# Causal scores over 32 rows, pooled scores over 64 rows in a ring of three banks, and a new order of calls on all engines

### Which function is being tuned?

```python
# causal attention, 16 heads of 16: q, k, v = x @ Wq, x @ Wk, x @ Wv
s = (q . k) * rel_emb[clip(|i - j|, 0, 16)], future keys masked
x = x + softmax(s / 4) @ v @ Wo + bo
# cross attention on ctx, 16 heads of 16, three levels of pooling of the keys (128, 64, 32 keys)
for level in 0, 1, 2:
    out += mha(x, mean of 2**level neighbouring keys and values)   # softmax(q . k / 4) @ v
```

### Which lines change?

- **Causal scores.** `by_head` (2048 columns per sequence) gives way to `a_km` (512 columns per sequence): keys are spread only over the two heads of a pair, and each product takes 32 rows (one pair) of queries and of keys. Each sequence has four banks of its own. All scores of a sequence are issued in one call, with one semaphore at the end, and a bank holds two pairs of heads that belong to two different groups of four.
- **Subtraction of the maxima.** For `t` = 0 GpSimd subtracts the maxima and ScalarE takes one exponential over 128 x 512; for `t` = 1 it stays a bias of VectorE's and four exponentials over 128 x 128.
- **Pooled scores.** `km` has 512 columns for each (sequence, half of the features) in place of 1024; each product takes 64 rows; the two products of a call go to successive banks of a ring of three (1, 2, 7).
- **Banks.** The work of this part is given other banks; later sublayers keep theirs.
- **Order.** The calls of all engines are put in another order in all sublayers but inside the experts' loop; the router's product comes ahead of `gate_up(0)`; 16 warm-up products in place of 10 at the start, 4 more after the first transposes.

```diff
-        km = carve(late, 0, T, H0, P)
+        km = carve(late, 0, T, DC, HC // 2, P)
-        by_head = carve(work_1, 8192, T, H0, P)
+        a_km = carve(work_1, 8192, T, DC, 2, P)
...
         def own(t):
-            return 6 + t
-        S_BANK = (4, 5)
-        PT_BANK = (0, 1)
-        O_BANK = ((6, 3), (7, 2))
+            return 4 * t
+        S_BANK = (1, 2, 7)
+        PT_BANK = (5, 6)
+        O_BANK = ((0, 3), (4, 3))
+        VL_BANK = (3, 1)
+        PAIRS = 4
+        def of_pair(r):
+            return slice(r * 2 * HD, (r + 1) * 2 * HD)
+        def a_bank(t, g):
+            return PS[:, 4 * t + g, :]
+        def a_score(t, h):
+            c, r, half = h // HC, h % HC // 2, h % 2
+            return a_bank(t, r)[:, (2 * c + half) * P:(2 * c + half + 1) * P]
+        def by_pool(t, g):
+            return t == 0
...
-            def a_keys_by_head(c):
-                gp.wait_ge(S["ld_const"], 2 * DMA)
-                gp.wait_ge(S["a_kT"], 2)
-                gp.tensor_tensor(by_head[:, 1, c * HC:(c + 1) * HC, :], over(kT[:, 1, c, :], 1, HC),
-                                 over(hmask, 2, P), ALU.mult).then_inc(S["a_kh"], 1)
+            def a_shift(t, g):
+                hs = slice(4 * g, 4 * g + 4)
+                gp.wait_ge(S["a_top"], t * 4 + g + 1)
+                gp.tensor_tensor(sc[:, t, hs, :], sc[:, t, hs, :], over(top[:, t, hs], 2, P), ALU.subtract)\
+                    .then_inc(S["a_shift"], 1)
             def keys_by_head(t, c):
-                gp.tensor_tensor(km[:, t, c * HC:(c + 1) * HC, :], over(kx[:, c, t, :], 1, HC), over(hmask, 2, P),
-                                 ALU.mult).then_inc(S["km"], 1)
+                gp.tensor_tensor(km[:, t, c], over(kx[:, c, t, :], 1, HC // 2), over(quad, 2, P), ALU.mult).then_inc(S["km"], 1)
...
             def a_exp(t, g):
-                act.wait_ge(S["a_low"], t * 4 + g + 1)
-                for h in range(4 * g, 4 * g + 4):
-                    k = act.activation(sc[:, t, h, :], sc[:, t, h, :], ACT.Exp, bias=low[:, t, h:h + 1],
-                                       scale=float(HD) ** -0.5)
+                if by_pool(t, g):
+                    act.wait_ge(S["a_shift"], g + 1)
+                    hs = slice(4 * g, 4 * g + 4)
+                    k = act.activation(sc[:, t, hs, :], sc[:, t, hs, :], ACT.Exp, scale=scale)
+                else:
+                    act.wait_ge(S["a_low"], g + 1)
+                    for h in range(4 * g, 4 * g + 4):
+                        k = act.activation(sc[:, t, h, :], sc[:, t, h, :], ACT.Exp, bias=low[:, t, h:h + 1], scale=scale)
...
-            def a_scores(t, g):
-                if t:
-                    pe.wait_ge(S["a_pT"], g + 1)
-                pe.matmul(PS[:, g, :], ident_r, hide4.rearrange("p h k -> p (h k)"), start=True, stop=False)
-                if t:
-                    m = pe.matmul(PS[:, g, :], qT[:, g // 2, :], by_head[:, t, 4 * g:4 * g + 4, :].rearrange(
-                        "p h k -> p (h k)"), start=False, stop=True)
-                else:
-                    for h in range(4 * g, 4 * g + 4):
-                        m = pe.matmul(PS[:, g, (h % 4) * P:(h % 4 + 1) * P], by_head[:, t, h, :],
-                                      kT[:, t, h // HC, :], start=False, stop=(h % 4 == 3))
+            def a_scores(t):
+                for r in range(PAIRS):
+                    pe.matmul(a_bank(t, r), ident_r, hide4.rearrange("p h k -> p (h k)"), start=True, stop=False)
+                pe.wait_ge(S["a_qT"], t + 1)
+                pe.wait_ge(S["a_kh"], t + 1)
+                for c in range(DC):
+                    for r in range(PAIRS):
+                        m = pe.matmul(a_bank(t, r)[:, c * 2 * P:(c + 1) * 2 * P], a_qT[of_pair(r), t, c, :],
+                                      a_km[of_pair(r), t, c].rearrange("p h k -> p (h k)"), start=False,
+                                      stop=(c == DC - 1))
                 m.then_inc(S["a_s_ps"], 1)
             def a_turn(t, g):
                 pe.wait_ge(S["a_exp"], t * 4 + g + 1)
+                pe.wait_ge(S["a_top"], t * 4 + (3 if g < 2 else 4))
...
-            def x_scores(t, q):
+            def x_scores(t, c):
+                n = t * NQ + 2 * c
...
-                pe.matmul(PS[:, S_BANK[n % 2], :], xq[:, t, c, :],
-                          km[:, t, GQ * q:GQ * (q + 1), :].rearrange("p h k -> p (h k)"), start=True, stop=True)\
-                    .then_inc(S["x_s_ps"], 1)
+                for half in range(2):
+                    lanes = slice(half * P // 2, (half + 1) * P // 2)
+                    pe.matmul(PS[:, S_BANK[(n + half) % 3], :], xq[lanes, t, c, :],
+                              km[lanes, t, c].rearrange("p h k -> p (h k)"), start=True, stop=True)\
+                        .then_inc(S["x_s_ps"], 1)
...
-            keep_warm(10, 0, xq[:, 0, 0, :])
+            keep_warm(16, 0, xq[:, 0, 0, :])
             for t in range(T):
                 ln_T(L_A, t)
+            keep_warm(4, 0, xq[:, 0, 0, :])
+            a_k(0)
+            a_k(1)
+            a_q(0)
+            a_scores(0)
+            a_values(0)
+            a_values(1)
+            a_q(1)
+            a_turn(0,0)
+            a_scores(1)
...
-            gate_up(0)
             pe.wait_ge(S["ln_T"], nth(L_E, T - 1))
...
             m.then_inc(S["r_ps"], 1)
+            gate_up(0)
             gate_up(1)
...
-            def a_split(t, c):
-                dv.tensor_tensor(by_head[:, t, c * HC:(c + 1) * HC, :],
-                                 over(PS[:, own(t), c * P:(c + 1) * P], 1, HC), over(hmask, 2, P), ALU.mult)\
-                    .then_inc(S["a_qh"], 1)
+            def a_split(t):
+                dv.tensor_tensor(a_km[:, t], over(two(PS[:, 4 + t, 0:D]), 2, 2), over(over(par, 1, DC), 3, P), ALU.mult)\
+                    .then_inc(S["a_kh"], 1)
             def a_lowest(t, g):
-                dv.wait_ge(S["a_s_ps"], t * 4 + g + 1)
+                dv.wait_ge(S["a_s_ps"], t + 1)
                 for h in range(4 * g, 4 * g + 4):
-                    k = dv.tensor_tensor_reduce(sc[:, t, h, :], PS[:, g, (h % 4) * P:(h % 4 + 1) * P], nA[:, :], 1.0,
-                                                -BIG, ALU.mult, ALU.max, top[:, t, h:h + 1])
+                    k = dv.tensor_tensor_reduce(sc[:, t, h, :], a_score(t, h), nA[:, :], 1.0, -BIG, ALU.mult, ALU.max,
+                                                top[:, t, h:h + 1])
                 k.then_inc(S["a_top"], 1)
-                dv.wait_ge(S["a_top"], t * 4 + g + 1)
-                dv.tensor_scalar(low[:, t, 4 * g:4 * g + 4], top[:, t, 4 * g:4 * g + 4], -float(HD) ** -0.5, None,
-                                 ALU.mult)\
-                    .then_inc(S["a_low"], 1)
+                if not by_pool(t, g):
+                    dv.wait_ge(S["a_top"], t * 4 + g + 1)
+                    dv.tensor_scalar(low[:, t, 4 * g:4 * g + 4], top[:, t, 4 * g:4 * g + 4], -float(HD) ** -0.5, None,
+                                     ALU.mult).then_inc(S["a_low"], 1)
```

More of the change, by code:

```diff
@@ L57, in _lay @@
     return at
-N_CONST = _lay(CONST_AT, (("ident", P), ("hmask", HC), ("means", 2 * P), ("trim", P), ("tri16", NE * NE), ("ones", P)))
-N_MADE = CONST_AT["hmask"][0]
+N_CONST = _lay(CONST_AT, (("ident", P), ("quad", HC // 2), ("par", 2), ("means", 2 * P), ("trim", P), ("tri16", NE * NE), ("ones", P)))
+N_MADE = CONST_AT["quad"][0]
 N_FIRST = CONST_AT["means"][0]
@@ L148, in row @@
             return rows[:, at:at + n]
-        ident, hmask, means, trim, ones = (const_of(n) for n in ("ident", "hmask", "means", "trim", "ones"))
+        ident, quad, par, means, trim, ones = (const_of(n) for n in ("ident", "quad", "par", "means", "trim", "ones"))
         tri16 = const_of("tri16").rearrange("p (a b) -> p a b", a=NE)
@@ L318, in ln_ps @@
         def ln_ps(layer, t):
-            bank = {L_X: 6, L_E: 6}.get(layer, 4) + t
+            bank = own(t) if layer == L_X else (6 if layer == L_E else 4) + t
             return PS[:, bank, 0:D]
         def own(t):
-            return 6 + t
-        S_BANK = (4, 5)
-        PT_BANK = (0, 1)
-        O_BANK = ((6, 3), (7, 2))
+            return 4 * t
[13 more added lines that the diff above has]
+            return t == 0
         GQ = 4
@@ L471, in dn_low @@
                     .then_inc(S["dn_low"], 1)
-            a_keys_by_head(0)
+            a_shift(0,0)
+            a_shift(0,1)
+            a_shift(0,2)
+            a_shift(0,3)
             bias(L_A,0,"a_bo")
-            a_keys_by_head(1)
             bias(L_A,1,"a_bo")
@@ L478, in _ @@
             keys_by_head(0,1)
+            ln(L_X,0)
+            x_sum_low(0,0)
             keys_by_head(1,0)
[L480 to L482 removed]
             x_shift_low(0,0)
@@ L502, in _ @@
             x_shift_low(1,3)
+            dn_low(0)
+            bias(L_X,0,"x_bo")
+            bias(L_X,1,"x_bo")
+            ln(L_E,0)
             w_low(0)
[L504 to L508, removed]
             dn_low(1)
```

(181 more changed lines are left out.)

147 lines of the change are left out of this document (69 added, 78 removed).

### What does the profiler show before the change?

The page is one execution under the profiler, slowest core; times in us unless marked ns, Lnnn a source line. Parts: engine busy times, 40 slices in busy tenths (PEclk is TensorE's granted clock), DMA queues, the critical chain, the costliest instruction groups (busy, mean ns, idle before and its releaser), DMA issues.

```text
span 183.6 us, 3362 instructions; the slowest of 8 cores (180.2 to 183.6 us)
## 1 busy us (share of the span) xinstructions
PE 166.9 (91%) x1132; PEld 145.8 (79%) x1132; DVE 126.1 (69%) x358; ACT 94.9 (52%) x249; POOL 85.8 (47%) x113
## 2 busy tenths in 40 slices
PE   7599979989899999979899999799996999998773
PEld 7299968768668789959799899699993995997552
DVE  4452883596985957471598599999988397667352
ACT  2101586447478969542833676487533468302510
POOL 3200696050546573491366798699707022043250
PEclk9999999999999999999999999999999999999978
DMA  6799999996000006700000000000000000000001
GB/s 110 195 376 314 343 326 367 315 345 221 10 0 2 4 0 175 302 0 0 0 0 5 0 0 4 0 0 4 2 2 0 0 4 0 0 4 0 0 2 57
DMA packets 4241, 16.00 MB, mean 87 GB/s; under 512 B 1120, under 2 KB 1536, under 8 KB 3200
## 3 DMA queue, kind: packets, MB, share of 16 engines
q1 hardware_dynamic: 3936, 15.72, 26.4%
q10 hardware_dynamic: 288, 0.07, 0.2%
HBM read 15.53 MB, written 0.26 MB: 86 GB/s over the span
## 4 chain that ended last, share of the span: by engine, by line
PE 63%; DVE 14%; POOL 6%; issue 6%; ACT 4%; DMA 4%; SPq 0%; DVEq 0%; POOLq 0%; ACTq 0%
PE PS L884 18%; PE PS L1190 12%; PE PS L1064 6%; DMA on_chip_aw<-aw 4%; PE PS L1218 4%; PE PS L1046 3%; PE PS L1027 3%; DVE on_chip_xn L1427 3%; PE PS L1205 3%; POOL on_chip_halves L465 2%; POOL on_chip_ln_rs L394 2%; DVE on_chip_X L1741 2%; PE PS L1297 2%; PE PS L953 2%; PE PS L896 2%
## 5 line engine op out<-in xcount | busy, mean ns | idle before, releaser
L1190 PE MATMUL PS<-on_chip_halves 128*128 128x256 f32 x258 | 35.4, 287 | 0.3 <-POOL on_chip_halves L465 0.3
L1190 PEld LDWEIGHTS PS<-on_chip_halves 128*128 128x128 f32 x258 | 32.6, 191 | 1.3 <-POOL on_chip_halves L465 0.7
L465 POOL TENSOR_TENSOR on_chip_halves<-on_chip_e_gu,on_chip_halves 128x512 fp32r<-128x512 f32 x16 | 22.0, 1372 | 6.6 <-ACT on_chip_halves L654 6.3
L394 POOL TENSOR_TENSOR on_chip_ln_rs<-on_chip_ln_varsb,on_chip_mhalf 128x1 f32<-128x1 f32 x12 | 7.0, 580 | 27.2 <-DVE on_chip_ln_varsb L1422 27.1
L551 ACT ACTIVATE on_chip_xnT<-PS 128x256 f32<-128x256 f32 x12 | 4.6, 384 | 20.6 <-PE PS L896 20.0
L1741 DVE SCALAR_TENSOR_TENSOR on_chip_X<-PS,on_chip_comb_sb,on_chip_X 128x256 f32<-128x256 f32 x34 | 14.8, 475 | 0.5 <-PE PS L1205 0.2
L575 ACT ACTIVATE on_chip_work<-on_chip_work,on_chip_low 128x128 f32<-128x128 f32 x32 | 10.2, 390 | 8.0 <-DVE on_chip_low L1454 8.0
L1218 PE MATMUL PS<-on_chip_halves 128*128 128x256 f32 x90 | 13.2, 284 | 1.2 <-POOL on_chip_halves L470 1.2
L755 ACT ACTIVATE on_chip_work<-PS 128x256 f32<-128x256 f32 (+1 forms) x22 | 8.3, 379 | 9.1 <-PE PS L1190 8.3
L1218 PEld LDWEIGHTS PS<-on_chip_halves 128*128 128x128 f32 x90 | 11.8, 192 | 1.4 <-POOL on_chip_halves L470 1.4
L1723 DVE TENSOR_TENSOR on_chip_work<-PS,on_chip_work 128x256 f32<-128x256 f32 (+1 forms) x22 | 9.3, 420 | 5.2 <-ACT on_chip_work L755 5.0
(11 more groups left out here) (206 smaller groups left out, 420.7 us busy)
## 6 DMA issues: line engine op xcount, KB each, us to landing
on_chip_e_gu<-e_gu SPq DMA_DIRECT2D x4, 1024.0 KB, 25.1
on_chip_e_dn<-e_dn SPq DMA_DIRECT2D x4, 512.0 KB, 27.4
on_chip_s_gu<-s_gu SPq DMA_DIRECT2D x1, 1408.0 KB, 17.6
on_chip_aw<-aw SPq DMA_DIRECT2D x2, 512.0 KB, 8.3
on_chip_xw<-xw SPq DMA_DIRECT2D x1, 1024.0 KB, 10.9
on_chip_mw<-mw SPq DMA_DIRECT2D x1, 1024.0 KB, 14.6
on_chip_late<-l_vg SPq DMA_DIRECT2D x1, 1024.0 KB, 7.0
on_chip_s_dn<-s_dn SPq DMA_DIRECT2D x1, 768.0 KB, 20.7
```

The costliest lines, as they stand in the source:

```text
L394: gp.tensor_tensor(ln_rs[:, i:i + 1], ln_var[:, i:i + 1], mhalf[:, 0:1], ALU.pow)\
L465: gp.tensor_tensor(half_of(wgu_low[b % NW], b), gate_up_of(b), half_of(wgu_high[b % NW].bitcast(F32), b), ALU.subtract).then_inc(S["w_low" ...
L1190: m = pe.matmul(ps, half_of(w[b % NW], b)[:, g, c, :], x[:, c, :, :].rearrange("p t k -> p (t k)"), start=(i == 0), stop=(i == len(steps) ...
```

### How fast was the old version?

| | before |
|---|---|
| time, median of 3 runs | 184.03 us |
| profiled execution's own time | 185.42 us |
| its span, slowest core | 183.6 us (cores: 180.2 to 183.6) |
| TensorE busy | 166.9 us, 91% |
| TensorE weight loads | 145.8 us, 79% |
| VectorE busy | 126.1 us, 69% |
| ScalarE busy | 94.9 us, 52% |
| GpSimd busy | 85.8 us, 47% |
| chain that ended last | TensorE 63%, VectorE 14%, GpSimd 6%, issue 6%, ScalarE 4%, DMA 4% |

### What happened to the run time?

Faster: a run takes 3.3% less time than it did.

The changed kernel is faster: 178.0 us, worked out as 184.0 times the ratio to the kernel before, 0.967 with a 95% interval of 0.961 to 0.974. The two executions behind that ratio took 178.42 and 177.53 us.

The account below looks back on a forecast made before the run. The prediction took the causal part as a relay with no engine full, and ScalarE as busy 12.02 of 14 us in the pooled part. It summed 6.5 + 1 - 1 = 6.5 us, or 177.5 us, range 172.5 to 182 us.

Parts of the forecast that it names:

- the causal part as a relay that sheds 6.5 us: Until the pooled scores start, no engine is full; the change makes these scores start about 6.5 us earlier.
- the freed scaling: Causal part, sequence 0: the four-column scaling, 6.1 us for 8 where one took 1.82 us, is taken away.
- the single exponentials: Causal part: behind GpSimd's subtractions (3.8 us for four), they let sequence 0's products with the values end at about 25 us.
- the separate banks: Causal part: sequence 1 gets banks of its own, within the 6.5 us; no size of its own.
- side-by-side products for the pooled scores: Pooled part: only if the two halves run side by side in the array do eight products cost 3.4 us less.
- the chain from there to the first pooled scores: From sequence 0's products with the values to the first pooled scores: 12.5 us, keeping its links.
- The stall: Causal part: ScalarE idle 8.0 us for the four-column scaling, read as VectorE held up while GpSimd spreads keys.
- The pooled part, forecast 1 us shorter: ScalarE is busy 12.02 of 14 us, so little of the side-by-side saving reaches the end; about 1 us in all.
- new waits: Second sequence: 1 us taken off the gain for its new waits.
- the ring: Pooled part: with the narrower spreads and the little side-by-side saving that reaches the end, it gives about 1 us.
- The later sublayers: Their new order counts as zero, give or take 1 us.
- The way to the other side: One semaphore and GpSimd's place hold back sequence 0's exponentials, later order loses 2 us: 186 us; chance of slower 0.10.

### Why was the prediction right in its time, and wrong in its cause?

The predicted 177.5 us and the measured 178.0 us agree, and the range held it. The agreement is luck in part: the prediction left out the largest term, made another too large, and expected no loss in the pooled part, where there was one.

**The main cause.** The attention scores run side by side in TensorE's array. The 16 instructions of a sequence's causal scores take 1.07 us over 32 rows each and 3.45 us over all rows; two pooled products take 1.06 us over 64 rows each and 1.72 us over all. That is 2 x 2.38 + 4 x 0.66 = 7.4 us of TensorE, most of it on the path. With causal and pooled products put back over all 128 rows (which adds other heads' rows to the scores), and everything else of the change kept, the mean span of the cores at a mean granted clock of 0.96 or more was 181.3 us, against 180.6 before and 174.8 with the change. In the kernel before, with single products narrowed to 64 rows between others over all rows, a product took 1.05 us in place of 0.86: the narrowing alone saves nothing. The Trainium skill, "TensorE: Matmul & The Clock Gate", section "Part 3: Packing small matmuls — row/col tiling", says that products on different groups of 32 rows run concurrently, and gives a speedup of 3.07 for four of 512 columns; the trace agrees, with 3.45 / 1.07 = 3.2 for 256 columns.

**The step that failed: the causal part as a relay that sheds 6.5 us.** The prediction said that no engine is full there and gave the whole lead at the first pooled scores to the freed scaling, the single exponentials and the separate banks. It weighed side-by-side products for the pooled scores alone and never counted them in the causal part. The lead was 8.1 us (42.8 to 34.7 us). With the causal products alone put back over all rows the kernel was 4.2 us slower: ScalarE's and VectorE's share of the relay cannot start before a sequence's scores, and the second block of scores stands in TensorE's list ahead of the first sequence's products with the values. Without any sharing the pooled scores start at 39.4 us, so the relay, the banks, the warm-ups and the order together give 3.4 us of the lead, about half of what the prediction gave them, and the sharing 4.7 us. They do not fall where the prediction put them either. It had all 6.5 us won by the end of the products with the values of sequence 0: there the lead was 6.1 us with the sharing and 1.4 us without it. And it had the chain from there to the first pooled scores keep its 12.5 us: that stretch fell from 12.75 to 10.8 us, with and without the sharing.

**The stall was read rightly; what it was worth was not tried by itself.** On core 0 before, the scaling of four columns started at 18.97 us and took 1.81 us, beside a spread of keys on GpSimd from 18.85 to 20.75 us; after the change the four that are left take 170 to 171 ns. The normalisation at the start of the second sublayer takes 0.42 us where it took 1.93, at 38.16 us beside another spread, from 38.03 us. The prediction did not name this second stall, and its 1.5 us are most of the 1.9 us by which the stretch up to the first pooled scores got shorter. The Trainium skill, "SBUF — State Buffer", section "SBUF: two separate sides", calls the port pair of VectorE and GpSimd an exclusive lock that one of them holds for a whole instruction; the durations agree with that. Both instructions stand in the chain of the kernel before, and got 1.6 and 1.5 us shorter: by an estimate from the chain, that is most of the 3.4 us that the rest of the change gave up to the pooled scores. With VectorE's scaling and ScalarE's four exponentials put back for sequence 0 the kernel was 1.0 us slower in span, but the wide spreads beside them were not put back, and the scaling took at most 0.68 us.

**The pooled part, forecast 1 us shorter, got 1.1 us longer** (35.9 to 37.05 us). The sharing works there: the prediction allowed it 3.4 us of TensorE, 2.6 us were measured (4 x 0.66), and putting the pooled products back over all rows made the part 2.0 us longer. The term that was mis-sized is the 1 us taken off for new waits: the rest of the change loses more. Without any sharing the part takes 39.6 us, 3.7 more than before, for the same columns. The trace shows two places: TensorE idle for 1.2 of 3 us around 40 us, after which its granted clock is 0.50, the 1.2 GHz level, for about 3 us and the causal output projection takes 2.08 us for four instructions (1.13 before); and from 51 to 55 us a pair of scores that comes after VectorE's maxima and ScalarE's exponentials, though TensorE had other work there and was idle for only 0.35 us of the 4. How the 3.7 us divide among these, the ring and the order was not tried.

**The later sublayers, forecast at zero give or take 1 us,** came to 0.4 us faster. The experts win 1.1 us; the router's product was put ahead of them, but that was not tried alone. The gated linear attention loses 1.3 us in the mean: 0.4 us on every core, and the rest because four of six cores run its first products at a low clock (0.60 from 132 to 136 us on core 0, where it was 1.00 from 140 to 144 us before), against one of eight before. The last sublayer wins 0.6 us, as three of eight cores had a low clock there before (0.57 on core 2 from 177 to 181 us) and took 5.8 us in place of 4.1.

**The way to the other side** that the prediction named, one semaphore holding back every exponential, did not happen: with a block of scores of 1.07 us the first maximum came 1.9 us earlier (13.3 against 15.2 us). With the causal products alone over all rows the block took 3.45 us and the first maximum came at 15.7 us, 0.5 us later than before; that kernel was still 1.1% faster than the one before.

### What carries over to other kernels?

When a contraction uses a fraction of the 128 rows, count what products on different rows save if they are issued one behind the other (here into different banks), and look for it wherever the diff narrows the rows, not only in the stage that looks bound by TensorE. A block of products also delays what stands behind it in TensorE's list, so both sequences' blocks can lie on the path. And a total that comes out right does not show that its terms did: here a term of 4.7 us was missing, another was 3.1 us too large, and a part forecast as no loss lost 1.1 us.

### What did the runs show of the hardware that was not expected?

- With 512 columns in both, one product over 64 rows between products over all rows cost more than a full one: 1.05 us against 0.86 from its start to the next product's. The Trainium skill, "TensorE: Matmul & The Clock Gate", section "Why this matters for your kernels", has a single product over 32 rows take as long as one over 128; for a lone one over 64 rows the measurement differs. Each of its two instructions took 626 ns in the median, against 594 ns over all rows.
- Instructions over 32 rows have the same length as over 128 (375 and 379 ns); only their spacing shrinks, from 216 ns (3.45 us / 16) to 67 ns (1.07 us / 16).
- In the kernel before with products over 64 rows each standing alone, the granted clock of one core stayed at 0.50 for 40 us in a row while TensorE was busy all the time, core 4:

```profile
60.00:100.00 40.00, 40.00 (x140) 28.93 (x139) 16.18 (x39) 17.31 (x53) 11.92 (x25) 0.50 0.06 17
```

No profiled execution of the other kernels shows so long a stretch at that level on any core. Whether the lone narrow products bring it about was not tried.
